# Four message-passing layers on one core: the register reads of the sums' addresses move behind the one-hot operations

### What does this kernel compute?

```python
def layer(x):                                   # cut to what layers 0, 2 and 3 share
    h = relu(layernorm(x))
    xj = h[col]                                 # a row of h for each edge
    msg = bilinear(xj, edge_attr_4)             # scalars and vectors, mixed by the layer's weights
    agg = segment_sum(msg, row, N)              # summed by destination
    return x + update(h, agg)                   # layers 0, 2: outer products of h and agg; layer 3: a linear map and relu
```

### Which lines change?

In the turns of layers 0, 2 (first function) and 3 (second function), `make_hot` of a slot-0 group goes ahead of `places` in VectorE's program. The first additions of that group still follow both. Nothing is added or removed.

```diff
@@ -1499,9 +1499,10 @@ (and the same at 1545)
                         for g in range(TURN):
                             if edges:
                                 n, s, _ = group_at(i, g)
+                                make_hot(i, g)
                                 if s == 0:
+
                                     at = places(n - 1, SLOTS)
-                                make_hot(i, g)
                                 add_all(n - 1, at[s], (s - 1) % SLOTS)
```

### Where does the old version spend its time?

How to read it: one execution, slowest core, us unless ns; L and a number is a source line. 1 busy time by engine, 2 the same in 40 slices (tenths; PEclk the granted TensorE clock), 3 DMA queues, 4 the chain that set the end, 5 groups by cost and what they waited for, 6 DMA issues and landing times.

```text
span 7460.7 us, 97823 instructions
## 1 busy us (share of the span) xinstructions
PE 4687.8 (63%) x26454; PEld 3084.0 (41%) x26454; DVE 4745.4 (64%) x10428; ACT 1063.1 (14%) x3313; POOL 5099.8 (68%) x5236
## 2 busy tenths in 40 slices
PE   3444432555555555568999999676677675666665
PEld 1001001343333333445655555454455554454454
DVE  7998861555455555577777777488888775444443
ACT  0000000011111111113333333111111111111110
POOL 4777777777777777666666666466666654777775
PEclk6555555666666666678899999588887876656655
DMA  2221012222222222243333335422222242333336
GB/s 69 56 63 51 4 14 56 61 63 60 61 65 61 63 62 63 55 53 87 80 83 85 84 80 79 56 57 56 55 56 56 55 59 58 95 94 94 94 93 60
DMA packets 522882, 483.25 MB, mean 65 GB/s; under 512 B 350976, under 2 KB 430142, under 8 KB 520894
## 3 DMA queue, kind: packets, MB, share of 16 engines
q0 software_dynamic: 225280, 329.68, 22.0%
q1 hardware_dynamic: 281404, 142.74, 7.9%
q10 hardware_dynamic: 16130, 10.00, 0.5%
HBM read 405.94 MB, written 76.11 MB: 65 GB/s over the span
## 4 chain that ended last, share of the span: by engine, by line
POOL 27%; issue 21%; DMA 19%; DVE 18%; PE 11%; DVEq 2%; ACT 1%; SPq 0%; POOLq 0%; ACTq 0%; another core or an unknown queue 0%
POOL common L636 11%; POOL slots_src L605 8%; DMA late<-slots_dst 7%; POOL slots_dst L605 7%; DVE sums L1412 5%; DMA common<-table,common 4%; DMA common<-table,late 4%; DVE late L1483 4%; DMA common<-slots_src 2%; PE psum L1179 2%; PE psum L1014 2%; DVE late L1477 2%; PE psum L1013 1%; DVE late L1565 1%; PE psum L1050 1%
## 5 line engine op out<-in xcount | busy, mean ns | idle before, releaser
L1020 PE MATMUL psum<-common 128*125 128x160 f32 (+1 forms) x5472 | 1438.0, 425 | 1955.9 <-DVE sums L1412 1775.8
L636 POOL DMA_INDIRECT common<-table,common x1824 | 1784.9, 979 | 904.4 <-issue 478.1
L636 POOL DMA_INDIRECT common<-table,late x1824 | 1746.3, 957 | 866.7 <-issue 487.8
L1020 PEld LDWEIGHTS psum<-common 128*125 128x125 f32 (+1 forms) x5472 | 1166.5, 262 | 2289.3 <-DVE sums L1412 1883.9
L1412 DVE TENSOR_TENSOR sums<-sums,psum 125x160 f32 (+2 forms) x3648 | 1165.5, 319 | 447.1 <-PE psum L1017 81.7
L605 POOL DMA_INDIRECT slots_src<-late x784 | 809.8, 1033 | 317.8 <-issue 238.7
L605 POOL DMA_INDIRECT slots_dst<-late x784 | 755.1, 963 | 240.6 <-issue 210.4
L1429 DVE TENSOR_TENSOR common<-common,iota_row 128x100 f32<-128x100 f32 x456 | 120.5, 264 | 1126.1 <-DMA common<-table,common 1117.2
L1429 DVE TENSOR_TENSOR late<-late,iota_row 128x128 f32<-128x128 f32 (+1 forms) x456 | 126.4, 277 | 701.8 <-DMA common<-table,late 694.2
L985 PE MATMUL psum<-sums,upto_b 128*128 128x504 bf16 x392 | 235.5, 601 | 534.5 <-DVE sums L1344 534.5
L1014 PE MATMUL psum<-late,common 128*32 128x160 f32 x1824 | 446.8, 329 | 0.0
(11 more groups left out here) (234 smaller groups left out, 7278.3 us busy)
## 6 DMA issues: line engine op xcount, KB each, us to landing
late<-slots_dst SPq DMA_DIRECT2D x152, 420.0 KB
slots_dst<-late SPq DMA_DIRECT2D x15, 2135.0 KB
common<-table,common POOLq DMA_INDIRECT x1824
common<-table,late POOLq DMA_INDIRECT x1824
late<-in_attrs SPq DMA_DIRECT2D x49, 544.0 KB, 12.4
slots_src<-late POOLq DMA_INDIRECT x784
slots_dst<-late POOLq DMA_INDIRECT x784, 2.2
common<-slots_src SPq DMA_DIRECT2D x152, 36.0 KB, 1.9
```

The costliest lines, as they stand in the source:

```text
L636: pool.indirect_dma_start(out=rows_x[:, s, t, :], out_offset=None, in_=table[layer], in_offset=bass.IndirectOffsetOnAxis(ap=rec[:, third, ...
L1020: last = mm(o[0:high, :], hot[:, s, t, 0:high], rows_x[:, s, t, :], start=opens, stop=True, skip_group_check=True)
```

### How long did it take before?

| | us |
|---|---|
| time before, median of 3 runs (lowest to highest) | 7469.54 (7462.74 to 7470.12) |
| the profiled execution's own time; its span | 7462.79; 7460.7 |
| busy: POOL; DVE; PE; ACT | 5099.8 (68%); 4745.4 (64%); 4687.8 (63%); 1063.1 (14%) |
| DMA, share of 16 engines' span: POOL's queue; the other large one | 22.0%; 7.9% |
| chain that ended last: POOL; issue; DMA; DVE; PE | 27%; 21%; 19%; 18%; 11% |
| L636, the gathers into the slots, two rows | 1784.9 and 1746.3 busy, mean of one 979 and 957 ns |
| L1429, the one-hot comparison, two rows: busy; idle before | 120.5 and 126.4; 1126.1 and 701.8, most until the gathers' DMA landed |
| L1412, the additions to the sums: busy; idle before | 1165.5; 447.1 |
| stretch of layer 0, 1178 to 3000 us: POOL; DVE; PE busy | 1369.68; 919.30; 961.04 of 1822.00 |
| stretch of layer 2, 4900 to 6170 us: POOL; DVE; PE busy | 799.91; 1021.19; 904.05 of 1270.00 |
| stretch of layer 3, 6175 to 7460 us: POOL; DVE; PE busy | 871.19; 530.18; 771.50 of 1285.00 |

### Did it help?

Change in run time: +1.1%.

The changed kernel took 7543.59 us (median of 4 runs, 7539.23 to 7556.73) beside 7466.14 us of the kernel before (median of 4, 7462.2 to 7470.12): 77 us slower, a ratio of 1.0107 with a 95% interval of 1.0089 to 1.0124.

A forecast was written before the change was run, and what follows sets the result against it. It took layers 0, 2 and 3 as bound by GpSimd gathering and VectorE building one-hots, adding the group before and returning its slot. Losses of 30 (layer 3), 17 (layer 2) and 8 us (layer 0) made 55: 7525 us, between 7468 and 7565.

The forecast's parts named there:

- The price of a read: Twelve addresses on VectorE: at most about 1.5 us, put at 1.2; bare behind the multiply, first addition 0.7 us later.
- What the front gives back: Ahead of the comparison: nothing won in layer 3, where the gather's DMA wait covers the reads; about 0.3 us in layer 2.
- strongest way to a faster kernel: Reads hold up comparisons whose wait is put to the DMA; TensorE starts earlier, 0.3 us per read, 7445 us; faster: 0.13.
- Layer 3, forecast 30 us: Layer 3: about 0.5 us times 75 reads lost, less some groups that wait for records, 30 us.
- with next to no slack: Layer 3: the slot returns just as GpSimd is ready, 140 times, 0.54 us on average beside 0.32 between gathers.
- Layer 0, forecast 8 us: Layer 0: a small loss of 8 us, since GpSimd's scatters leave most slots free early.
- most slots free early: Layer 0: GpSimd's scatters leave most slots free early, so late returns cost only 8 us.
- Layer 2, forecast 17 us: Layer 2: about 0.4 us times 75 reads, written as 25 us, less what other waits take up, so 17.
- The forecast's loop by way of the late slot: Layers 0, 2, 3: GpSimd gathers, VectorE compares, adds, returns the slot; one return in three comes 0.7 us later.

### Why was the prediction right, and where its terms were off?

The main cause is that the reads now stand bare on VectorE. The load of twelve addresses starts as the one-hot multiply starts and outlasts it (0.85 us beside 0.58), so the first of four additions starts about 1.3 us after the multiply's start and not 0.5, in one group of three, 225 times. Of the 81 us between the two profiled executions, layer 2 lost 39.4, layer 0 26.5 and layer 3 12.8. With the addresses read ahead as before and once more behind, the comparison kept its place, the additions were 0.67 us late, and the kernel took 7509.58 us, 61.7 above the kernel before; with the addresses read twice behind, the additions were 1.70 us late and it took 7695.21 us, 247 above.

A turn is nine groups, and the three groups of a third of it use slots 0, 1 and 2. The late additions are those of a slot-0 group; they add the group before, so the slot that they give back late is slot 2.

*The price of a read.* The forecast put the read at 1.2 us, so that the first addition would follow the multiply by about 1.2 us and be 0.7 us late; 1.30 and 0.80 were measured. Right. It was read from one place where the comparison came 1.5 us after a reduce started, with 0.30 us of idle time: a gap behind a long operation tells only the part that sticks out, so the start of that operation has to be taken.

*What the front gives back.* The forecast said that ahead of the comparison the reads cost little, since the wait for the gather covers them. Right in layer 3, and 0.3 us a read in layer 2 was right on average (0.78 us a turn of three reads in the two places where anything was won). But one gap of layer 2 that the profile put down to the gather's DMA, 0.90 us on average, shrank to 0.46: part of it had been the read. The forecast's strongest way to a faster kernel, reads that hold up comparisons whose wait is put down to the DMA, was so in this one group of nine. A wait row names the releaser that came last by the trace, and a register read has no row there.

*Layer 3, forecast 30 us, measured 12.8.* The step that failed is "with next to no slack". It was read from GpSimd's last release being the slot 140 times, for 0.54 us on average beside 0.32 between any two gathers. Of these 140, 117 are not the first gather of a group and cannot be a wait for a slot; of the 23 that are, only 5 are for slot 2, which the change makes late. So there was slack: the slot-1 group behind the late additions waited for its gather anyway, and that wait fell from 192.4 to 126.8 us. What was left over reached GpSimd, which then waited for slot 2 in 24 groups of 75. With the addresses read twice behind, 1.70 us late, the same layer lost 64.7 us: the first 0.80 us of lateness cost 0.17 us a read, the next 0.90 us 0.69.

*Layer 0, forecast 8 us, measured 26.5.* The mechanism was right, the size was not: "most slots free early" did not hold for enough of them. GpSimd waited for slot 2 in 21 groups of 75 before, 26.9 us in all, and in 24 after, 51.2 us: 24.3 us more, nearly the loss. With slot 2 given back ahead of the additions, the place of the reads made 2.4 us in this layer and 2.1 in layer 3: in these two layers the loss goes by way of that slot.

*Layer 2, forecast 17 us, measured 39.4.* The forecast took 0.4 us a read as lost and let other waits take up a part of it. Nothing took it up: from one group to the next VectorE lost 0.80, 0.82 and 0.69 us behind the three reads of a turn and won 0.45 and 0.33 ahead of two, 1.48 us a turn or 37 us in 25 turns. The forecast's loop by way of the late slot is not the route either: GpSimd waited for slot 2 in 3 groups of 75 there before, and with that slot given back early the layer gained nothing with the reads ahead and still lost 42.7 us with them behind. What GpSimd waits for in layer 2 is slot 0, as three lines of the trace before show:

```profile
5497.30 1.67 DVE L1412 TENSOR_TENSOR sums<-sums,psum 125x160 f32 x4
...
5499.34 1.23 POOL L636 DMA_INDIRECT common<-table,common  x1 [3.98 <-DVEq L1419]
...
5506.85 0.27 DVE L1429 TENSOR_TENSOR common<-common,iota_row 128x100 f32<-128x100 f32 x1 [5.24 <-DMA common<-table,common]
```

VectorE's additions of a slot-1 group give slot 0 back, GpSimd gathers into it at once, and VectorE waits for that gather two groups later, in the longest such place of a turn 4.46 us on average before and 4.58 after. From the late additions to that return VectorE stands idle no less than before in two of the three places of a turn (0.72 us) and 0.16 us less in the third, so the return is late too: GpSimd's waits for slot 0 grew from 214.7 to 246.4 us in the layer, and the wait for the gather absorbed nothing. Whether an early return of slot 0 would win the loss back was not tried.

The sum, 55 us, was seven tenths of the 79 us that the three layers lost, with two layers too low and one too high; that the total lies near rests partly on these errors offsetting each other. Two of its workings do not come out as written: 0.4 times 75 is 30 us and not 25, and the way to a faster kernel, 0.3 us won per read, was put at 7445 us, where 75 reads give 7447 and all 225 give 7402.

### What carries over to other kernels?

A read of addresses into an engine's registers is cheap where the engine waits or works anyway and bare where the next instruction needs it at once, so put it under the longest operation or wait ahead of its use. To say what a delay costs, ask of each stage whose list of work sets the pace: a stage that waits takes up a small delay and passes on most of a larger one. Before a wait row is taken as slack or the lack of it, sort out the rows that can be that wait at all, and for which buffer: here 23 of 140 could, and 5 of them concerned the slot that became late. To tell a slot's return from an engine's own lateness, give that slot back early in both versions and compare the two layer by layer; where the waits are for another slot, the comparison says nothing of it.

### What did the runs show of the hardware?

VectorE's queue has the reads in rows of their own, though they count nowhere as busy. The trace after, line of the load:

```profile
L1400 DVEq TENSOR_LOAD <-order x308: 352/849/878, 1134.7 to 7519.5; - x154
```

One instruction loads all addresses of a `places`: 849 ns for twelve. In the trace of before, 603 ns were taken for the eight at the head of layer 3 and 352 ns for the four at its end. That is some 62 ns for each address and 100 ns for the rest, an estimate worked out from the three. The load of the slot-0 group whose timelines are shown above, before and after:

```profile
L1400 DVEq TENSOR_LOAD <-order x1: 847/847/847, 5544.0 to 5544.0; - x1
L1400 DVEq TENSOR_LOAD <-order x1: 850/850/850, 5539.5 to 5539.5; - x1
```

Before, it ran while VectorE was still at the reduce ahead of it (5543.52 to 5544.73), and the comparison started at 5545.03. After, it started beside the multiply (5539.40 to 5539.98) and ended at about 5540.4, and the addition started at 5540.70.

The Trainium skill, in "Runtime: NRT & Kernel Launch", section "Instruction fetch mechanics", puts such a load at about 200 ns a register, and the Trainium skill speaks on that page of registers loaded from HBM. Here the source is a tile in SBUF, and the trace shows 849 ns for twelve, 71 ns each: for this source the measurement decides.
